# Six transfers of feed-forward weights spaced four slots apart, each behind the placement of a group's maxima

### Which function is being tuned?

```python
h1 = _ln(x, n1_g, n1_b)
x = _attn(h1, h1, q1, k1, v1, o1_w, o1_b, heads) + x
h2 = _ln(x, n2_g, n2_b)
x = _attn(h2, context, q2, k2, v2, o2_w, o2_b, heads) + x
h3 = _ln(x, n3_g, n3_b)
proj = h3 @ ff_w1 + ff_b1
a, g = jnp.split(proj, 2, axis=-1)
ff = a * jax.nn.gelu(g, approximate=False) @ ff_w2 + ff_b2
return ff + x
```

### What does the change do?

The first two transfers move from (1, 7) and (1, 16) to (1, 1) and (1, 5); the third keeps (2, 13); the other three move from (2, 15), (2, 16), (2, 17) to (2, 17), (3, 1), (3, 5). All of these slots place a group's maxima, and the transfer is issued behind that placement. The DMA that spreads the inverses over `rsb` moves from slot 19 to slot 17, ahead of the transfer that stands there. On GpSimd the roundings of the fourth and fifth part stay ahead of the layer norm of the last half; the rounding of the sixth goes behind `features_lo`.

```diff
-WA_LOAD_AT = ((1, 7), (1, 16), (2, 13), (2, 15), (2, 16), (2, 17))
+WA_LOAD_AT = ((1, 1), (1, 5), (2, 13), (2, 17), (3, 1), (3, 5))
@@
-SP_AT = {"stack A": 11, "gather": 13, "spread": 19}
+SP_AT = {"stack A": 11, "gather": 13, "spread": 17}
@@
             if q == 2:
                 wa_lo_part(2)
-                for k in range(3, 2 * DC):
-                    wa_hi_part(k)
+                wa_hi_part(3)
+                wa_hi_part(4)
             norm(1 + q)
             normalize(1 + q)
             features_lo(1 + q)
+            if q == 2:
+                wa_hi_part(5)
             if q < 2:
                 stack(pool, f"q{q}A", 0, (1,))
```

### What does the profiler show before the change?

One profiled execution on the slowest core, in us unless ns is written; L12 is line 12 of the kernel. 1 busy time (PEld: TensorE's weight loads), 2 busy tenths in 40 slices (PEclk: granted clock), 3 DMA queues, 4 the chain that ended last, 5 costly groups with the idle time before them and its releaser, 6 DMA issues.

```text
span 265.5 us, 6584 instructions; the slowest of 8 cores (258.9 to 265.5 us)
## 1 busy us (share of the span) xinstructions
PE 232.8 (88%) x1895; PEld 170.0 (64%) x1895; DVE 172.0 (65%) x329; ACT 155.6 (59%) x304; POOL 95.4 (36%) x109
## 2 busy tenths in 40 slices
PE   0187999899999998999998984999999999999995
PEld 0165866755555656555756542475565999999994
DVE  6875366968888896888896781589950539432212
ACT  8464323778887585886576871566776673313221
POOL 7545610033032025504425902372501435733322
PEclk9997999779999999999999997799999999999999
DMA  6999751300120312340001457000404000010001
GB/s 158 264 345 303 291 189 40 79 3 21 26 70 1 90 34 72 101 144 3 2 23 59 114 176 289 1 3 20 148 12 156 0 2 0 4 49 4 0 1 49
DMA packets 12697, 22.21 MB, mean 84 GB/s; under 512 B 3656, under 2 KB 7192, under 8 KB 12664
## 3 DMA queue, kind: packets, MB, share of 16 engines
q1 hardware_dynamic: 11848, 19.57, 23.5%
q0 software_dynamic: 816, 2.23, 2.6%
HBM read 12.08 MB, written 1.74 MB: 52 GB/s over the span
## 4 chain that ended last, share of the span: by engine, by line
PE 70%; issue 7%; ACT 7%; DMA 7%; DVE 6%; SPq 1%; ACTq 0%; POOL 0%; DVEq 0%; POOLq 0%
PE ps L322 22%; PE ps L594 13%; PE ps L562 10%; PE ps L575 9%; PE ps L767 7%; DMA wqk1r<-wqk 4%; ACT pr L843 3%; DMA qs<-rows 3%; DVE nm L1020 3%; PE ps L607 3%; PE ps L511 1%; PE ps L518 1%; ACT onraw L861 1%; DVE h L1000 1%; PE ps L690 1%
## 5 line engine op out<-in xcount | busy, mean ns | idle before, releaser
L1020 DVE TENSOR_REDUCE nm<-ps 128x1 f32<-128x512 f32 x160 | 101.5, 682 | 28.2 <-PE ps L562 27.7
L843 ACT ACTIVATE pr<-ps 128x512 f32<-128x512 f32 x160 | 86.4, 600 | 22.4 <-PE ps L575 19.7
L575 PE MATMUL ps<-qs,ks 64*128 64x256 f32 x320 | 66.8, 320 | 7.5 <-DMA qs<-rows 4.3
L562 PE MATMUL ps<-ks,qs 63*128 63x512 f32 x160 | 62.5, 464 | 0.6 <-DVE nm L1020 0.2
L575 PEld LDWEIGHTS ps<-qs,ks 64*128 64x128 f32 x320 | 45.8, 194 | 14.8 <-issue 13.6
L594 PE MATMUL ps<-pr,v 128*17 128x256 f32 x640 | 44.7, 400 | 0.0
L562 PEld LDWEIGHTS ps<-ks,qs 63*128 63x128 f32 x160 | 28.3, 192 | 21.5 <-issue 20.6
L322 PE MATMUL ps<-h,wah 128*128 128x256 f32 x180 | 33.1, 279 | 0.1
L322 PEld LDWEIGHTS ps<-h,wah 128*128 128x128 f32 x180 | 27.2, 188 | 0.4 <-issue 0.4
L1296 POOL TENSOR_TENSOR u<-u 128x256 fp32r<-128x256 f32 x20 | 17.3, 868 | 28.0 <-ACT u L941 28.0
L933 ACT ACTIVATE gate<-ps,small_sb 128x256 f32<-128x256 f32 x20 | 9.4, 475 | 26.8 <-PE ps L322 26.8
(11 more groups left out here) (130 smaller groups left out, 357.3 us busy)
## 6 DMA issues: line engine op xcount, KB each, us to landing
war<-wa SPq DMA_DIRECT2D x6, 640.0 KB, 6.3
wbr<-wb SPq DMA_DIRECT2D x2, 800.0 KB, 4.7
outs<-onraw SPq DMA_DIRECT2D x8, 128.0 KB, 2.1
qs<-sq POOLq DMA_DIRECT2D x8, 128.0 KB, 2.3
wqk1r<-wqk SPq DMA_DIRECT2D x3, 320.0 KB, 9.7
qs<-sq SPq DMA_DIRECT2D x7, 128.0 KB, 2.3
ks<-sq_v SPq DMA_DIRECT2D x3, 256.0 KB, 5.3
ks<-sq_pr SPq DMA_DIRECT2D x3, 256.0 KB, 3.3
```

The source lines that it names most:

```text
L562: nc.tensor.matmul(ps[:, turn_bank("smax", i, qt), :], qs[rows_of(h, STACK), h // 2, toks], keys_of(p)[0][rows_of(h, STACK), h // 2, :], s ...
L575: ins = nc.tensor.matmul(ps[:, scores_bank(i, pair), (kt % 2) * HALF:(kt % 2) * HALF + HALF], keys_of(p)[0][rows_of(h, ROWS), h // 2, kt * ...
L843: nc.scalar.activation(pr_pairs[pair][:, i % ring, :, :].rearrange("p k n -> p (k n)"), ps[:, scores_bank(i, pair), :], ACT.Exp, scale=SCA ...
L1020: nc.vector.tensor_reduce(nm[:, G % 2, qt, row:row + 1], ps[:, turn_bank("smax", i, qt), :], AX_X, ALU.max, negate=True).then_inc(smax_use ...
```

### How fast was the old version?

| what | us |
|---|---|
| time, median of 3 runs (lowest to highest) | 267.43 (266.7 to 267.98) |
| the profiled execution: its own time | 267.26 |
| the profiled execution: span of the slowest core (core 2) | 265.5 |
| spans of the eight cores | 258.9 to 265.5 |
| busy on core 2: TensorE / VectorE / ScalarE / GpSimd | 232.8 / 172.0 / 155.6 / 95.4 |
| `war<-wa`, median from issue to landing | 6.3 |

### What was expected?

TensorE was taken to bound the attention phases, stopped by one transfer. 267.43 us less 7.15 for wait and slow stretch gives 260.3, with 0.4 given back 260.7 us; range 259.0 to 264.0 us.

### Faster or slower?

New time over old: 0.9736, so faster.

| what | before | after |
|---|---|---|
| time, median (lowest to highest) of the runs side by side | 267.06 us (266.39 to 267.98) | 259.91 us (259.75 to 260.36) |
| ratio after / before, 95% interval | | 0.9736 [0.9699, 0.9774] |
| spans of the eight cores, profiled execution | 258.9 to 265.5 us | 255.5 to 258.1 us |

The account below looks back on a forecast made before the run.

Parts of the forecast that it names:

- The size: Projection of 2.58 us starts 39.96 us apart in one phase, 47.11 the next: wait and slow stretch cost 7.15 us.
- The clock: Behind the wait for the maxima, TensorE works slower for some us: sixteen value products take 1.84 us there.
- The model: Phase before: one transfer at 113.16 us, maxima at 114.73, no wait for a placement; taken as model for the change.
- The room behind a placement: Other transfers go out behind a placement, with four slots, about 8 us, to land, against their median of 6.3 us.
- What remained: 0.4 us given back for a small remaining delay behind the third transfer and for cores whose loss is smaller.
- Earlier first transfers, earlier spread, later rounding: Earlier first two parts and spread free nothing on the chain; moved rounding adds no GpSimd work, ends before TensorE wants it.
- The reason given for the delay: Small DMA with a group's maxima, issued at 154.88 us behind three 640 KB transfers, needs 7.48 us; the scores wait.
- The slower outcome that was named: Stalls of 3.6 us at (3, 1), (3, 5) and behind the third transfer, 10.8 for 7.15: 271.1 us; slower 0.03.

### Why was the prediction right?

The main cause: three transfers of 640 KB were in flight when the small DMA (4 KB) that places one group's maxima was issued, in slot (2, 17). That placement then took 5.7 to 8.35 us over the eight cores, TensorE stood idle for it for 2.5 to 5.1 us, and worked at half its clock for some us behind it. The proof is the kernel after with only the last three transfers put back at their old slots, so that three stand ahead of that placement again: 267.50 us, ratio to before 1.0019 [0.9991, 1.0046], with all other parts of the change kept.

- The size. The prediction took the loss from the distance of one recurring projection in two phases, 39.96 and 47.11 us, and called the difference of 7.15 us the whole gain. After the change that distance is 39.91 us on the same core, and the medians differ by 267.06 - 259.91 = 7.15 us. The agreement to the hundredth is luck: the interval of the ratio allows 6.0 to 8.0 us, and the other seven cores, none of them the slowest, lost 4.3 to 6.9 us between the same two projections. Reading the loss from a recurring piece of work holds the wait and everything that it drags behind it; the wait alone, 4.3 us, would have given 263 us.
- The clock. The prediction said that TensorE works slower behind the wait. Between 162 and 169 us its granted clock was 0.53 (nearly all at 1.2 GHz) before, and 1.00 (2.4 GHz) after. The wait came first: the clock was still 1.00 from 158 to 162 us, when TensorE was busy for 0.35 of 4 us. The Trainium skill's page TensorE: Matmul & The Clock Gate, section HAM oscillation, describes the same course, a wait on a DMA after which the next work starts throttled, and prices it at half of the throttled time; by that an estimate for 162 to 169 us is about 3.3 us (half of the 6.6 us that a mean of 0.53 makes), and the rows leave 7.15 - 4.3 = 2.9 us for it and the restart.
- The clock is what makes a short wait dear. With two transfers ahead of the placement in place of three, the waits shrank to 0.9 to 2.6 us, but the time was still 265.34 us. One core there waited 1.5 us and lost 3.0 between its projections; another waited 1.0 us, kept its clock and lost 1.0.
- The model. The prediction took the phase before, with one transfer ahead of the placement and no wait, for what the change would give. That held on all eight cores.
- The room behind a placement was overstated. The prediction gave each transfer four slots, about 8 us, to land before the next placement, against a median of 6.3 us for one transfer. On core 2 SyncE issued the fourth transfer at 155.73 us and the next placement at 160.93, which leaves 5.2 us, and the transfer took just these 5.2 us to land. No core waited for that placement all the same, so the step did no harm, but it had no slack of the size given.
- What remained was over-counted: the prediction gave back 0.4 us for a remaining delay behind the third transfer and for cores that lose less. No core waits on a placement after the change. The time is 0.8 us below the forecast; half of that is this 0.4, the other half is that the kernel before, run side by side, took 267.06 us and not 267.43.
- Earlier first transfers, earlier spread, later rounding. The prediction gave them nothing. With the DMA that spreads the inverses alone back at slot 19 the kernel took 260.11 us against 259.91, ratios 0.9744 and 0.9736 with intervals that overlap almost wholly. The two earlier transfers and the moved rounding were not undone by themselves; the 267.50 us above hold all of these parts and show no gain. The rounding that moved ends in time on the slowest core, as GpSimd's timeline and the chain after show; whether it could have stayed ahead of the norm was not tried:

```profile
180.52 1.24 POOL L1262 CAST wah<-war 128x1280 fp32r<-128x1280 f32 x1
```

```profile
183.51 1.42 PE ps L690 x10
```

- The reason given for the delay was half of it. The prediction said that the small DMA is late because it is issued behind the transfers. With that one placement issued from ScalarE's own queue, and a fourth transfer in flight by that, it still took 4.9 to 6.6 us and the kernel 266.10 us. And with the three transfers issued right behind the placement, the next DMA with a deadline, the spread of 128 KB, was issued ahead of them and yet took 8.38 us on one core of eight, the slowest; that kernel took 264.24 us. So the load in flight delays a DMA whatever its queue, and can delay one that was issued ahead of it; how much the order in one queue adds was not separated. How the DMA engines divide their time between the two was not measured. The Trainium skill's page DMA: Bandwidth & Descriptors, section Queues, rings and completion order, says that each DMA engine takes turns between queues packet by packet, and that the write that reports an end lands only after every earlier write of that engine, across its queues. By the second sentence a queue of its own could not make a small DMA independent of large ones; the 4.9 to 6.6 us go with it and do not prove it.
- The slower outcome that was named, a stall of 3.6 us at each of three placements (271.1 us), did not come up. Issued behind a placement, with nothing else urgent, even a burst of three cost nothing in the time: with it at slots (3, 1), (3, 2) and (3, 3) the kernel took 259.41 us.

### What carries over to other kernels?

Before placing a large prefetch, list the small DMAs that an engine will wait for while it is in flight, those issued just ahead of it as well as those behind it, with the slack of each; put the prefetch where that list is empty, and then it may well be a burst. Price a stall of TensorE by the distance of a recurring piece of work, not by the wait: here 4.3 us of wait cost 7.15. Halving a stall may bring little, since the clock can fall for a short one too: waits about half as long brought 1.8 us of the 7.15. Remove it.

### What did the runs show of the hardware?

- The length of the wait does not settle whether the clock falls. With two transfers ahead of the placement, cores that waited 1.0 and 0.9 us kept a granted clock of 1.00, while one that waited 0.9 us had a mean of 0.93 from 150 to 175 us and lost 2.4 us between the projections (126.02 to 168.34, against 39.9 without a loss). With the burst one placement later, a core had a granted clock of 0.50 from 164 to 167 us though its longest wait of TensorE from 150 to 172 us was 0.3 us. What else brings the clock down was not found.
- A small DMA beside three transfers of 640 KB took 5.7 to 8.35 us from the same queue and 4.9 to 6.6 us from another.
- In the kernel before, of the cores 0 and 1, 2 and 3, 4 and 5, 6 and 7, one of each two waited 1.4 to 2.6 us longer than the other (3.0 and 5.1, 4.3 and 2.9, 2.5 and 5.1, 3.4 and 4.9 us). What makes the difference was not looked into.
